# Whole fp32 projections in place of three split products, in a fused attention and expert kernel

## The edit

The four projections take whole fp32 operands: one matmul in place of three. The split weights w_hi and w_lo and the copies and subtractions that made them go; 0.25 is multiplied into Wq in place, once. The splits of ctx, normalised x and attention rows go as well: xT and attnT are now plain copies out of PSUM by ScalarE, and ctx is read as it was loaded, from two buffers in turn. The load of ctx now waits for the v projection of two rows earlier. The splits of q and k behind the projections stay. Leading blank lines of the file go too, which shifts line numbers.

```diff
 
     ident = keep["ident"]
     w_raw = sb("w_raw", [P, 4, KC, D])
-    w_hi = sb("w_hi", [P, 4, KC, D], F32R)
-    w_lo = sb("w_lo", [P, 4, KC, D], F32R)
     WQ, WK, WV, WO = range(4)
     wg = sb("wg", [P, KC, EXPERTS])
     bqk = sb("bqk", [P, 2, KC])
...
     ones = sb("ones", [HEADS, TOK])
 
     x_rows = sb("x_rows", [P, QT, D])
-    ctxT = sb("ctxT", [P, KC, TOK])
+    ctxT = [sb(f"ctxT{p}", [P, KC, TOK]) for p in range(2)]
     xn = sb("xn", [P, QT, D])
-    ctxT_hi = sb("ctxT_hi", [P, KC, TOK], F32R)
-    ctxT_lo = sb("ctxT_lo", [P, KC, TOK], F32R)
-    xT_hi = sb("xT_hi", [P, KC, TOK], F32R)
-    xT_lo = sb("xT_lo", [P, KC, TOK], F32R)
+    xT = sb("xT", [P, KC, TOK])
     q_hi = sb("q_hi", [P, KC, TOK], F32R)
     q_lo = sb("q_lo", [P, KC, TOK], F32R)
     k_hi = sb("k_hi", [P, KC, TOK], F32R)
...
     quad_sb = sb("quad_sb", [P, NQ, TOK])
     recip = sb("recip", [P, QT, HEADS])
     attn = sb("attn", [P, QT, D])
-    attnT_hi = sb("attnT_hi", [P, KC, TOK], F32R)
-    attnT_lo = sb("attnT_lo", [P, KC, TOK], F32R)
+    attnT = sb("attnT", [P, KC, TOK])
     x_again = sb("x_again", [P, QT, D])
     x_res = sb("x_res", [P, QT, D])
     x2 = sb("x2", [P, QT, D])
...
 
 
     s = {n: sem("a_" + n) for n in (
-        "ident_in weights_in w_hi_done w_lo_done bias_done first_k_cleared cleared values_cleared ones_set "
-        "x_in ctx_in x_again_in k_stacked q_stacked x2_stored xn2_stored "
+        "ident_in weights_in wq_scaled bias_done first_k_cleared cleared values_cleared ones_set "
+        "x_in x_again_in k_stacked q_stacked x2_stored xn2_stored "
         "xT_filled k_filled q_filled v_filled mT_filled scores_filled scoresT_filled "
         "pv_filled oT_filled attnT_filled proj_filled xn2T_filled gate_filled "
-        "ctxT_hi_done xT_hi_done k_hi_done q_hi_done exp_done quad_saved attnT_hi_done xn2T_saved "
-        "ctxT_lo_done xT_lo_done k_lo_done q_lo_done v_saved m_row_done max_done recip_done "
-        "attn_done attnT_lo_done x2_done ln1_stats ln2_stats gate_saved "
+        "xT_done k_hi_done q_hi_done exp_done quad_saved attnT_done xn2T_saved "
+        "k_lo_done q_lo_done v_saved m_row_done max_done recip_done "
+        "attn_done x2_done ln1_stats ln2_stats gate_saved "
         "xn_done x_res_done xn2_done").split()}
 
+    ctx_in = [sem(f"a_ctx_in{p}") for p in range(2)]
     m_placed = [sem(f"a_m_placed{p}") for p in range(2)]
     ones_placed = [sem(f"a_ones_placed{p}") for p in range(2)]
     WEIGHT_DMAS = 9 * 16
...
 
         sp.dma_start(x_rows[:], x_dram[0]).then_inc(s["x_in"], 16)
         sp.dma_start(ident[:], io["ident"]).then_inc(s["ident_in"], 16)
-        sp.dma_start(ctxT[:], ctx_dram[0]).then_inc(s["ctx_in"], 16)
+        sp.dma_start(ctxT[0][:], ctx_dram[0]).then_inc(ctx_in[0], 16)
         for n, b in enumerate(("bq", "bk")):
             sp.dma_start(bqk[:, n], io[b].rearrange("(c p) -> p c", p=P),
                          allow_slow_non_contiguous=True).then_inc(s["weights_in"], 16)
...
             if active(i - 1):
                 place_m(i, par, -1, 3)
             if active(i + 2):
-                at_least(sp, s["ctxT_lo_done"], i + 1, 1, 1)
-                sp.dma_start(ctxT[:], ctx_dram[i + 2]).then_inc(s["ctx_in"], 16)
+                at_least(sp, s["v_filled"], i, 1, 1)
+                sp.dma_start(ctxT[par][:], ctx_dram[i + 2]).then_inc(ctx_in[par], 16)
             if active(i - 1):
                 at_least(sp, s["x_res_done"], i - 2, 1, 1)
                 sp.dma_start(x_again[:], x_dram[i - 1]).then_inc(s["x_again_in"], 16)
...
 
     @block.tensor
     def _(pe):
-        def three(out, lhs_hi, lhs_lo, rhs_hi, rhs_lo, first, last):
-
-            nc.tensor.matmul(out, lhs_hi, rhs_hi, start=first, stop=False)
-            nc.tensor.matmul(out, lhs_hi, rhs_lo, start=False, stop=False)
-            return nc.tensor.matmul(out, lhs_lo, rhs_hi, start=False, stop=last)
-
         def transpose_rows(rows, out):
 
             for c in range(KC):
...
                                                rows[:, t, c * P:(c + 1) * P], ident[:])
             return last
 
-        def project_T(w, src_hi, src_lo, out):
+        def project_T(w, src, out):
 
             for m in range(KC):
                 for c in range(KC):
-                    cols = slice(m * P, (m + 1) * P)
-                    last = three(out[:, m * TOK:(m + 1) * TOK], w_hi[:, w, c, cols], w_lo[:, w, c, cols],
-                                 src_hi[:, c, :], src_lo[:, c, :], c == 0, c == KC - 1)
+                    last = nc.tensor.matmul(out[:, m * TOK:(m + 1) * TOK], w_raw[:, w, c, m * P:(m + 1) * P],
+                                            src[:, c, :], start=(c == 0), stop=(c == KC - 1))
             return last
 
-        def project(w, src_hi, src_lo, out):
+        def project(w, src, out):
 
             for t in range(QT):
                 for c in range(KC):
-                    cols = slice(t * P, (t + 1) * P)
-                    last = three(out[:, t * D:(t + 1) * D], src_hi[:, c, cols], src_lo[:, c, cols],
-                                 w_hi[:, w, c, :], w_lo[:, w, c, :], c == 0, c == KC - 1)
+                    last = nc.tensor.matmul(out[:, t * D:(t + 1) * D], src[:, c, t * P:(t + 1) * P],
+                                            w_raw[:, w, c, :], start=(c == 0), stop=(c == KC - 1))
             return last
 
-        def fill(i, name):
+        def fill(i, par, name):
 
 
             b = i + ROW_OF[name]
...
                 transpose_rows(attn, out).then_inc(s["attnT_filled"], 1)
             elif name == "k":
                 at_least(pe, s["v_saved"], i, 1, 1)
-                at_least(pe, s["attnT_lo_done"], i - 2, 1, 1)
-                at_least(pe, s["ctxT_lo_done"], b, 1, 1)
-                project_T(WK, ctxT_hi, ctxT_lo, out).then_inc(s["k_filled"], 1)
+                at_least(pe, s["attnT_done"], i - 2, 1, 1)
+                if active(b):
+                    pe.wait_ge(ctx_in[(par + 1) % 2], (b - (par + 1) % 2) * 8 + 16)
+                project_T(WK, ctxT[(par + 1) % 2], out).then_inc(s["k_filled"], 1)
             elif name == "v":
                 at_least(pe, s["k_lo_done"], b, 1, 1)
-                project(WV, ctxT_hi, ctxT_lo, out).then_inc(s["v_filled"], 1)
+                project(WV, ctxT[(par + 1) % 2], out).then_inc(s["v_filled"], 1)
             elif name == "proj":
-                at_least(pe, s["attnT_lo_done"], b, 1, 1)
-                project(WO, attnT_hi, attnT_lo, out).then_inc(s["proj_filled"], 1)
+                at_least(pe, s["attnT_done"], b, 1, 1)
+                project(WO, attnT, out).then_inc(s["proj_filled"], 1)
             elif name == "xT":
                 at_least(pe, s["x2_done"], i - 2, 1, 1)
                 at_least(pe, s["xn_done"], b, 1, 1)
                 transpose_rows(xn, out).then_inc(s["xT_filled"], 1)
             elif name == "q":
-                at_least(pe, s["xT_lo_done"], b, 1, 1)
-                project_T(WQ, xT_hi, xT_lo, out).then_inc(s["q_filled"], 1)
+                at_least(pe, s["xT_done"], b, 1, 1)
+                project_T(WQ, xT, out).then_inc(s["q_filled"], 1)
             elif name in ("oT0", "oT1"):
                 t = int(name[2])
                 if name == "oT0":
...
                     at_least(pe, s["q_lo_done"], i + 1, 1, 1)
                     at_least(pe, s["quad_saved"], b, NQ // 2, NQ // 2)
                 else:
-                    at_least(pe, s["attnT_lo_done"], i - 2, 1, 1)
+                    at_least(pe, s["attnT_done"], i - 2, 1, 1)
                     at_least(pe, s["v_saved"], i + 1, 1, 1)
                 for g in range(NQ):
                     last = nc.tensor.transpose(out[:, g * P:(g + 1) * P],
...
                 if active(i):
                     scores_for_max(i, par, step)
                 if at(i, -1) and step == 7:
-                    pe.wait_ge(s["w_lo_done"], 4)
+                    pe.wait_ge(s["weights_in"], WEIGHT_DMAS)
+                    pe.wait_ge(s["wq_scaled"], 1)
                 for name in AT_STEP.get(step, []):
-                    fill(i, name)
+                    fill(i, par, name)
 
         pe.wait_ge(s["ident_in"], 16)
         run(pe, iteration)
...
     @block.scalar
     def _(act):
         act.wait_ge(s["weights_in"], WEIGHT_DMAS)
-        for n in range(4):
-            nc.scalar.activation(w_hi[:, n], w_raw[:, n], ACT.Copy,
-                                 scale=0.25 if n == WQ else 1.0).then_inc(s["w_hi_done"], 1)
 
         def hi(name, dst, done):
 
...
                 if step == 1 and active(i - 2):
                     at_least(act, s["attnT_filled"], i - 2, 1, 1)
                     at_least(act, s["proj_filled"], i - 3, 1, 1)
-                    hi("attnT", attnT_hi, "attnT_hi_done")
-                if step == 2 and active(i + 1):
-                    at_least(act, s["ctx_in"], i + 1, 16, 16)
-                    at_least(act, s["v_filled"], i, 1, 1)
```

(29 more changed lines are left out.)

## The program it belongs to

```python
q = layernorm(x) @ Wq + bq                    # per row: 256 x 256 @ 256 x 256
k = ctx @ Wk + bk
v = ctx @ Wv + bv
p = softmax(q_h @ k_h.T * 0.25)               # 16 heads of 16 features
x = x + concat_h(p @ v_h) @ Wo + bo
n = layernorm(x)
scores = softmax(n @ Wg.T); the top two, renormalised, are the weights of two experts
x = x + sum over both experts of weight * ((a * sigmoid(b)) @ Wo2.T + bo2)   # [a, b] = n @ W1[e].T + b1[e]
```

## The kernel as it stood

| What | Value |
|---|---|
| median of 3 runs | 1029.2 us (1027.52 to 1029.79) |
| span of the profiled execution | 1028.0 us |
| TensorE matmul / weight load busy | 778.2 us (76%) / 662.2 us (64%) |
| VectorE busy | 612.7 us (60%) |
| ScalarE busy | 408.7 us (40%) |
| GpSimd busy | 412.2 us (40%) |
| TensorE busy from 90 to 540 us | 331.17 of 450 us, granted clock 0.84 |

### One profiled run, no edit

One profiled execution on the slowest core, in us unless ns is written; L12 is line 12 of the kernel. 1 busy time (PEld: TensorE's weight loads), 2 busy tenths in 40 slices (PEclk: granted clock), 3 DMA queues, 4 the chain that ended last, 5 costly groups with the idle time before them and its releaser, 6 DMA issues. The chain is left out here.

```text
span 1028.0 us, 21144 instructions
## 1 busy us (share of the span) xinstructions
PE 778.2 (76%) x5619; PEld 662.2 (64%) x5620; DVE 612.7 (60%) x1207; ACT 408.7 (40%) x844; POOL 412.2 (40%) x862
## 2 busy tenths in 40 slices
PE   2656796669666966697669401699999999999993
PEld 2545585558555755575557301688888888888883
DVE  4534564457445744574445199667777767767763
ACT  2234453345333533353336160543343344334331
POOL 6111331233123312331122384156666666666662
PEclk9678988898889888898889855599999999999998
DMA  5556634673467346744661590023333333333332
GB/s 126 70 78 73 102 77 82 84 112 67 80 84 112 67 77 86 110 69 75 83 84 46 202 360 5 17 43 52 57 57 52 57 54 55 52 57 52 57 53 26
DMA packets 60068, 81.01 MB, mean 79 GB/s; under 512 B 10880, under 2 KB 43296, under 8 KB 59904
## 3 DMA queue, kind: packets, MB, share of 16 engines
q1 hardware_dynamic: 46400, 61.67, 32.8%
q0 software_dynamic: 13632, 18.91, 11.9%
HBM read 37.01 MB, written 17.83 MB: 53 GB/s over the span
## 5 line engine op out<-in xcount | busy, mean ns | idle before, releaser
L581 DVE TENSOR_REDUCE neg_max<-scores 128x2 f32<-128x512 f32 x256 | 174.1, 688 | 240.6 <-PE scores L406 238.7
L483 ACT ACTIVATE probs<-scoresT 128x512 f32<-128x512 f32 x256 | 147.5, 592 | 245.2 <-PE scoresT L417 243.9
L406 PE MATMUL scores<-k_stack,q_stack 128*128 128x256 f32 x512 | 125.6, 332 | 147.4 <-DMA q_stack<-zeros 111.1
L406 PEld LDWEIGHTS scores<-k_stack,q_stack 128*128 128x128 f32 x512 | 89.7, 217 | 182.6 <-issue 170.9
L1048 POOL DMA_INDIRECT out_rows<-y,to_rows x71 | 115.1, 1621 | 78.3 <-POOL to_rows L1041 29.9
L683 POOL TENSOR_TENSOR norm<-mv,eps 128x2 f32<-128x2 f32 x32 | 6.2, 195 | 332.5 <-DVE mv L552 331.8
L417 PE MATMUL scoresT<-q_stack,k_stack 128*128 128x256 f32 x512 | 123.9, 328 | 0.5 <-ACT probs L483 0.5
L1150 DVE TENSOR_TENSOR gate_in<-hb_ps,b_all 128x512 f32<-128x512 f32 x71 | 49.1, 692 | 88.8 <-PE hb_ps L1066 88.0
L1115 ACT ACTIVATE y<-y_biased,weight 128x256 f32<-128x256 f32 x71 | 36.1, 509 | 163.1 <-DVE y_biased L1141 139.5
L1031 POOL DMA_INDIRECT rows<-token_rows,from_rows x71 | 73.4, 1034 | 58.7 <-POOL from_rows L1027 58.7
L417 PEld LDWEIGHTS scoresT<-q_stack,k_stack 128*128 128x128 f32 x512 | 88.6, 215 | 4.5 <-issue 0.7
(11 more groups left out here) (177 smaller groups left out, 1936.6 us busy)
## 6 DMA issues: line engine op xcount, KB each, us to landing
k_stack<-k_hi SPq DMA_DIRECT2D x32, 256.0 KB, 6.1
q_stack<-q_hi SPq DMA_DIRECT2D x32, 256.0 KB, 10.5
w_raw<-in_W1T SPq DMA_DIRECT2D x8, 1024.0 KB, 8.5
x_rows<-in_x SPq DMA_DIRECT2D x16, 256.0 KB, 8.7
ctxT<-in_ctxT SPq DMA_DIRECT2D x16, 256.0 KB, 2.8
k_stack<-k_lo SPq DMA_DIRECT2D x16, 256.0 KB, 6.0
q_stack<-q_lo SPq DMA_DIRECT2D x16, 256.0 KB, 12.2
x_again<-in_x SPq DMA_DIRECT2D x16, 256.0 KB, 2.9
```

The source lines that it names most:

```text
L406: last = nc.tensor.matmul(mx[:, h % 2, t * TOK:(t + 1) * TOK], qs[par][:, h, t * P:(t + 1) * P], ks[par][:, h, :], start=True, stop=True)
L483: nc.scalar.activation(probs[:, h % 8, :], st[:, h % 2, :], ACT.Exp).then_inc(s["exp_done"], 1)
L581: nc.vector.tensor_reduce(neg_max[:, :, h:h + 1], mx[:, h % 2, :].rearrange("p (t k) -> p t k", t=QT), AX.X, ALU.max, negate=True).then_in ...
```

## Measured

New time over old: 1.0064, so slower.

The changed kernel takes 1035.39 us (median of 4, 1033.7 to 1037.06) against 1028.62 us before (1027.52 to 1029.79): a ratio of 1.0064, interval 1.0047 to 1.0081. It is slower by 6.8 us, less than half of the 14 us forecast, and inside the range of 1030 to 1058 us. The profiled execution of the changed kernel spans 1032.8 us against 1028.0 us, so the two traces show 4.8 us of it.

A forecast was written before the change was run, and what follows sets the result against it. TensorE was taken to limit part of each attention iteration and transfers the rest; 1029 us + 17 for fp32 blocks - 2 for weight splits = 1044 us. It predicted 1043 us, range 1030 to 1058.

The forecast's parts named there:

- That the three projections lie on the path: Attention stage: transfers into q_stack start behind output, k and q projections, so their TensorE time is on every iteration's path.
- The wait itself: Attention stage: a row's scores wait for the last transfer into q_stack, 96.9 us in about fourteen rows, some 7 us each.
- The price of a block: Projections on TensorE: 0.45 us as one fp32 matmul against 0.36 us as three fp32r ones, +0.09 us a block.
- That vector and scalar work is off the path: Each row: VectorE's three subtractions of 0.68 us and ScalarE's copy of 0.60 us mostly aren't waited for.
- That the time of an iteration grows by what is added to its path: Attention iterations: twelve blocks on the path add +1.1 us an iteration, +17 us over sixteen rows.
- The start: Kernel start: 2.50 us of weight splitting goes, 2 us given back, since projections take longer at the low clock.
- The strongest other side: First half of an iteration: steps between engines pace it, dropping subtractions saves 0.7 us a row, about 1018 us; faster 0.12.

## Review

### Why the prediction was right in direction and more than twice too large

**What happened.** Whole fp32 projections do cost TensorE time on the path, 0.86 us for each row of the batch. In the steady iterations the clock paid that back: TensorE, which starts each row at 1.2 GHz, was back at 2.4 GHz 4.1 us after a row's start in place of 5.9 us, and an iteration took 34.05 us against 34.06 us. So in place of the 14 us forecast the kernel lost 6.8 us (1028.6 to 1035.4 us). The two traces show 4.8 us of them, almost all in the last rows of the attention stage; the other 2 us aren't located.

**That the three projections lie on the path: right.** The forecast said that the transfers which the next row's scores wait for start behind the output, k and q projections. With TensorE kept busy in the wait by filler matmuls, so that its granted clock stayed at 1.00, the time from a row's first scores to its first k transfer was 15.55 us with the split products and 16.41 us with whole fp32 ones; iterations took 31.3 and 32.12 us, the whole kernels 996.7 and 1008.1 us. There the change cost 11.4 us. The wait itself was read too low: the forecast spread 96.9 us over fourteen rows, some 7 us each, where these are 11 starts and a steady row waits 8.5 us. The sum doesn't use it.

**The price of a block: nearly right at the high clock.** The projections multiply by 128x128 blocks of weights. I took 0.45 us for a block as one whole fp32 product against 0.36 us as three products of fp32r, the rounded form of fp32: +0.09 us. The two filled kernels give 0.86 us for twelve blocks, +0.07 us, so 0.43 us a block. The product of probabilities and values, from which I took it, was a fair guide. This makes 14 us of the 17 us forecast for sixteen rows.

**That vector and scalar work is off the path: right for the vector work in the steady iterations.** Without VectorE's three subtractions, and with all fp32r products still there, an iteration took 34.08 us (34.06 us before). Only the first iterations got shorter, and the whole took 1027.1 against 1029.45 us. The changed kernel lacks these subtractions too, so part of what its first iterations lost may have been paid back there. The copy of ctx on ScalarE was not taken away by itself.

**That the time of an iteration grows by what is added to its path: the step that failed.** The forecast multiplied +1.1 us by sixteen rows, so it counted TensorE time at one clock. In the kernel before, each row starts at 1.2 GHz after 8.5 us of waiting for transfers, and runs at that clock for 5.9 us. In the changed kernel it runs at it for 4.1 us. The value product that follows 4.1 us after the start took 1.91 us before and 1.07 us after. This gives back about half of 1.8 us, or 0.9 us, for 0.86 us added, and iterations take 34.06 and 34.05 us. The trace of before had both halves of this: a clock of 0.51 behind a row's start, and the same product 1.07 us long elsewhere. I read the first as a fixed part of the iteration. It is a part whose length depends on where the start falls against the rise of the clock, and that moved when the iteration's work grew.

The Trainium skill, in "TensorE: Matmul & The Clock Gate", Part 1: The HAM clock gate, says that the window in which the monitor behind the clock watches TensorE's activity is free-running and does not reset when a kernel starts. The traces are in keeping with it and don't test it: in steady iterations of both kernels the clock was high for about 24 us and low for about 10 us in turn, together the 34.1 us of an iteration, and what differs is when in that turn a row starts, 5.9 or 4.1 us ahead of the rise.

**How far this carries.** Not far. With another 0.86 us added to the k projection the kernel took 1048.4 us, 13 us more, close to the full price: iterations of 35.85, 35.03, 34.67 and 34.44 us in turn, with the clock rising 6.2, 4.4, 3.6 and 3.0 us after their starts. Why the pattern settles for the first addition and not for the second isn't settled by these runs. Nor do they show that a first addition of another size would have been paid back as exactly.

**Where the 6.8 us are.** The traces (1028.0 and 1032.8 us) have 0.3 us up to the start of the last full iteration, 4.4 us from there to the transposes of the last row behind its output projection, and 0.1 us in all the rest. Of the 4.4 us, 1.4 us lie ahead of the same transposes of the row before it: the clock rose 4.67 us after the start of the last full iteration in place of 2.95 us, worth 0.9 us, and two output projections are longer. The other 3.05 us lie in the last row, behind which nothing follows that could give time back: in the changed kernel the clock fell to 1.2 GHz at about 573.5 us, ahead of the last output projection, which took 3.78 us; before the change it fell behind it. With 25 small filler matmuls in TensorE's waits of these rows, the clock stayed up, the projection took 1.99 us and the stretch around it 14.6 in place of 17.4 us, and the kernel 1033.6 us. The same filler in the kernel before brought nothing (1029.05 us). So the low clock in the last rows costs 2.8 us in the trace, and by the medians about 2 of the 6.8 us, which is little more than their spread. With the filler in both, the last rows differ by 0.9 us in place of 4.4 us, and the kernels still by 4.6 us. That rest wasn't isolated: in the trace of the changed kernel with this filler, whose attention loop is otherwise the same, the last full iteration started 2.2 us later than without it, mostly from the first six iterations, in which the clock and the rows had not yet settled.

**The start.** I gave back 2 us for the weight splits. The first row's scores started 1.0 us earlier (33.89 against 34.89 us). The first k projection no longer waits for the splits, but at the low clock it then takes 3.4 us up to the start of the q projection, in place of 2.7 us. That is +0.18 us a block at 1.2 GHz against +0.07 us at 2.4 GHz: at the low clock the two records of a whole product start 0.43 us apart and the three fp32r products 0.21 us. The one price for a block holds at the high clock only.

**The strongest other side.** I had said that steps between engines might pace the first half of an iteration, and that the subtractions would then be worth 0.7 us a row. They were worth nothing in the steady iterations. I had not seen the rival that came true in part: a cost that is real and is given back by the clock.

### What to carry to other kernels

Where TensorE waits some 8 us in each iteration and starts again at half clock, split its work on the path by clock, and ask when in the iteration the clock rises; a change of under a microsecond can move that moment and be paid back, or can move a projection at the end of the stage to the low clock, where here it took twice as long. To price a change of TensorE work in such a loop, fill the wait in both versions and compare those: here that showed 0.86 us a row where the plain kernels showed none. A cost or a gain that such a loop hides is just as real, and the filler itself was worth 3%.

### What the runs showed of the hardware that was not expected

- Filler matmuls in the wait for transfers (34 products of the 128x128 identity in each row) kept the granted clock at 1.00 and took the kernel before from 1029.45 to 996.7 us, although they do no useful work; the 5.9 us at low clock after each start were worth 2.8 us a row.
- A loop can fall into step with the clock: iterations of two kernels whose TensorE work differs by 0.86 us both settled at 34.1 us, from different beginnings (32.4 to 34.5 us and 32.2 to 34.9 us in the second to fourth iteration).
- A whole fp32 matmul of 128x128 by 256 columns takes 0.43 us at 2.4 GHz, against 0.12 us for fp32r: 3.6 fp32r ones, so that a split in three products is the quicker of the two, by 0.07 us a block. At 1.2 GHz the first k projection of four blocks took 3.4 us whole and 2.7 us split.
